# A wait every ten tiles on GpSimd's latest scatter, in the second graph convolution of a GNN kernel

## The edit

In the second convolution, before the gather of tiles 10, 20, ..., 190, GpSimd waits until its latest scatter, that of tile n - 9, has landed. Scatters, gathers, buffers and all other waits stay as they are, and so does the first convolution.

```diff
@@ -1569,7 +1569,7 @@
 
                 ls, clear = phase_sems(name + "_")
 
-                LAG = 8
+                LAG, REST = 8, 10
                 table, w, b_all = (t1, w_2, b2_all) if second else (ta, w_1, b1_all)
                 row = lb("row", [P, R, D], F32)
                 sT = lb("sT", [P, R, P], F32)
@@ -1594,6 +1594,9 @@
                             if n < ET:
                                 if n >= R:
                                     pool.wait_ge(t_ready, n - R + 1)
+                                at = n - 1 - LAG
+                                if second and n % REST == 0 and at >= 0:
+                                    pool.wait_ge(stored[at % R], at // R * 16 + 16)
                                 pool.indirect_dma_start(out=row[:, n % R, :], out_offset=None, in_=table,
                                                         in_offset=bass.IndirectOffsetOnAxis(ap=idx[:, int(second), n:n + 1], axis=0)
                                                         ).then_inc(got[n % R], 16)
```

## The computation

```python
h = jnp.maximum(_layernorm(x, axis=-1), 0.0)
x = x + _L0_gnn_ref(h, ...)                       # HGT layer
h = jnp.maximum(_layernorm(x, axis=-1), 0.0)
x = x + _L1_gnn_ref(h, W1, b1, W2, b2, src, dst)  # two graph convolutions

def _graph_conv(h, src, dst, W, b):
    ones = jnp.ones(src.shape[0], dtype=h.dtype)
    out_deg = jnp.clip(jax.ops.segment_sum(ones, src, num_segments=n), 1.0)
    in_deg = jnp.clip(jax.ops.segment_sum(ones, dst, num_segments=n), 1.0)
    h = h * jax.lax.rsqrt(out_deg)[:, None]
    agg = jax.ops.segment_sum(h[src], dst, num_segments=n)
    agg = agg * jax.lax.rsqrt(in_deg)[:, None]
    return jax.nn.relu(agg @ W + b)
```

## The kernel as it stood

| | before |
|---|---|
| median of 3 runs | 3024.95 us (3024.44 to 3026.71) |
| the profiled execution's own time | 3026.64 us |
| span of its profile | 3024.9 us |
| GpSimd (POOL) busy | 1838.1 us, 61% of the span |
| VectorE (DVE) busy | 2036.7 us, 67% |
| TensorE (PE) busy | 1949.5 us, 64% |
| ScalarE (ACT) busy | 1137.7 us, 38% |
| first gather and last scatter of the second convolution start | 2509.65 us, 3016.8 us |

### Profiler output for the unedited kernel

One profiled execution on the slowest core, in us unless ns is written; L12 is line 12 of the kernel. 1 busy time (PEld: TensorE's weight loads), 2 busy tenths in 40 slices (PEclk: granted clock), 3 DMA queues, 4 the chain that ended last, 5 costly groups with the idle time before them and its releaser, 6 DMA issues. The chain is left out here.

```text
span 3024.9 us, 48868 instructions
## 1 busy us (share of the span) xinstructions
PE 1949.5 (64%) x12706; PEld 1506.4 (50%) x12706; DVE 2036.7 (67%) x6764; ACT 1137.7 (38%) x3211; POOL 1838.1 (61%) x2417
## 2 busy tenths in 40 slices
PE   4620005999999999999999368778757773333332
PEld 1100004888888888888888334445434552222221
DVE  7985556777777777787777677777755554333333
ACT  0000004666656666666665235455442221111111
POOL 0002326777777777787777234545547776777776
PEclk9975557999999999999999678989875555555555
DMA  1006765566565556665565134444434443222222
GB/s 49 0 19 227 251 217 132 154 155 160 153 156 156 153 153 158 157 158 156 152 154 153 41 94 120 123 128 117 128 89 135 131 130 82 71 71 71 71 71 53
DMA packets 400270, 374.38 MB, mean 124 GB/s; under 512 B 60254, under 2 KB 342269, under 8 KB 397032
## 3 DMA queue, kind: packets, MB, share of 16 engines
q1 hardware_dynamic: 360856, 276.76, 33.8%
q0 software_dynamic: 31360, 64.76, 9.5%
q10 hardware_dynamic: 7806, 29.98, 2.4%
HBM read 227.43 MB, written 147.13 MB: 124 GB/s over the span
## 5 line engine op out<-in xcount | busy, mean ns | idle before, releaser
L814 POOL DMA_INDIRECT att_xsd<-xt,ends_i x392 | 403.8, 1030 | 177.8 <-issue 148.7
L1674 DVE TENSOR_TENSOR_SCAN conv_sT<-keep,conv_sT,conv_pT 128x128 f32<-128x128 bf16 x390 | 187.2, 480 | 383.6 <-PE conv_pT L1649 383.1
L1649 PE MATMUL conv_pT<-ident,conv_row 128*128 128x128 f32 x392 | 182.3, 465 | 404.9 <-ACT conv_row L1634 328.0
L1649 PEld LDWEIGHTS conv_pT<-ident,conv_row 128*128 128x128 f32 x392 | 74.3, 190 | 497.7 <-ACT conv_row L1634 384.4
L1008 PE MATMUL att_kvc<-att_hm,w_kv 128*128 128x128 f32 x2352 | 296.1, 276 | 0.0
L1359 POOL TENSOR_TENSOR edge_glm<-edge_gl,edge_mask 128x1536 f32<-128x1536 f32 (+1 forms) x56 | 153.2, 2736 | 213.3 <-PE edge_pc L1450 206.3
L976 ACT ACTIVATE att_nx<-att_nx,att_nnm,att_nrs 128x128 f32<-128x128 f32 x391 | 170.3, 482 | 297.1 <-POOL att_nnm L845 297.1
L1008 PEld LDWEIGHTS att_kvc<-att_hm,w_kv 128*128 128x128 f32 x2352 | 280.0, 193 | 0.0
L952 ACT ACTIVATE att_nhb<-att_nxr 128x128 f32<-128x128 f32 x391 | 168.6, 478 | 277.5 <-DMA att_nxr<-xt 277.5
L1655 PE MATMUL conv_pm<-w,conv_sT 128*128 128x128 f32 x784 | 259.1, 434 | 11.0 <-DVE conv_res L1681 10.6
L1102 DVE TENSOR_TENSOR att_kvm<-att_kvc,att_rel_in 128x1024 f32<-128x1024 f32 x196 | 240.0, 1224 | 31.7 <-PE att_kvc L1021 9.8
(11 more groups left out here) (242 smaller groups left out, 5002.3 us busy)
## 6 DMA issues: line engine op xcount, KB each, us to landing
att_mask_in_t<-type_row SPq DMA_DIRECT2D x196, 192.0 KB
xt<-xr ACTq DMA_DIRECT2D x23, 1224.0 KB
att_nxr<-xt SPq DMA_DIRECT2D x97, 262.0 KB
att_rel_in<-rel_row SPq DMA_DIRECT2D x196, 128.0 KB, 3.4
out_dram<-att_not SPq DMA_DIRECT2D x97, 256.0 KB
ta<-att_nhs SPq DMA_DIRECT2D x97, 256.0 KB
xr<-in_x_dram SPq DMA_DIRECT2D x22, 1088.0 KB, 6.1
xd_rows<-att_xsd SPq DMA_DIRECT2D x196, 65.5 KB, 3.7
```

The lines of the kernel that those rows point to most:

```text
L814: pool.indirect_dma_start(out=xsd[:, v, k, :], out_offset=None, in_=xt, in_offset=bass.IndirectOffsetOnAxis(ap=ends_i[:, n, k:k + 1], axis ...
L1649: nc.tensor.transpose(pT[:, n % 2, 0:P], row[:, n % R], ident[:]).then_inc(t_ready, 1)
L1674: dve.tensor_tensor_scan(sT[:, n % R], keep[:, n * P:(n + 1) * P], pT[:, n % 2, 0:P], before, ALU.mult, ALU.add).then_inc(s_ready, 1)
```

## A guess before measuring

GpSimd was taken to bound the second convolution; 19 added waits at 1.0 to 1.4 us, say 1.3 us, cost 19 to 27 us, likeliest about 24 us, giving 3049 us, range 3042 to 3058 us.

## Measured

Slower: a run takes 1.1% more time than it did.

| | before | after |
|---|---|---|
| median | 3026.58 us (3024.44 to 3027.99, 6 runs) | 3060.51 us (3058.07 to 3061.56, 6 runs) |
| span of the profile | 3024.9 us | 3057.0 us |
| first gather to last scatter of the second convolution, by their starts | 507.1 us | 541.3 us |

The ratio is 1.0111, 95% interval [1.0098, 1.0124]: slower by 33.9 us, which is 1.79 us for each of the 19 waits. The stage of the change grew by 34.2 us (now from 2507.96 to 3049.24 us, before from 2509.65 to 3016.76 us), so the loss lies there.

What follows compares the result with a forecast made beforehand.

Steps and rivals of the forecast that it cites:

- GpSimd sets the pace and can't give a pause back: Second convolution: GpSimd's back-to-back gather and scatter take 2.59 us a tile, without slack, so no wait is given back later.
- a scatter lands 2.3 us after its start: Second convolution's scatters: landing 2.3 us after the start, 2.2 to 3.0 us over 115 of them.
- The wake-up: GpSimd, from the scatter's landing to the waiting gather's start: estimated at 0 to 0.4 us.
- The way to the other side: GpSimd's issues, quicker with a drained queue: 7 us back, 3042 us; near 2985 us if gaps halve; faster given 0.03.

## Review

### Why the direction was right and the size wrong

**What costs the time.** GpSimd bounds the second convolution with 1.98 us of work and two gaps of 0.30 us a tile. The change makes it stand idle 19 times until a scatter just issued has landed and GpSimd has started again: the gather that waits starts about 3.0 us after the scatter's start, and 1.31 us after it in the kernel before. All of the measured 33.9 us is idle time of GpSimd: in the profile, 33.1 us more before the 19 gathers that wait, and 1.44 us before one scatter. It is this and not the wait as such: with the wait moved to the scatter issued one tile earlier, which lands while GpSimd still has the latest scatter to do, the kernel took 3025.82 us, the same as before (0.9998 [0.9988, 1.0008]), and with twice as many waits it took 3092.51 us in its one run, about twice the loss.

**The step "GpSimd sets the pace and can't give a pause back" was right.** The loss per wait was 1.79 us with 19 waits and 1.74 us with 38, and GpSimd's busy time before and after the change is the same within 0.3 us.

**The step "a scatter lands 2.3 us after its start" was right.** It was 2.27 us at the usual pause, 2.75 us at the first and 3.14 us at one other. The Trainium skill, page "DMA: Bandwidth & Descriptors", section "Anatomy of one DMA — SWDGE (gpsimd) path", fits a fixed 2.0 us plus bytes/436e3 to a DMA of this kind, which gives an estimate by that page of 2.15 us for these 64 KB. The trace is near it for the scatters (2.27 us), and not for the gathers of the same size, which landed 3.1 us after their start in the median.

**The wake-up, put at 0 to 0.4 us from the usual gap of 0.30 us, is the step that failed.** It measured 0.75 us at 18 of the 19 pauses. The sum on it had 1.3 us a wait, 24 us and 3049 us in all, 27 us at most by its own terms and 3058 us as the upper end; measured were 1.79 us a wait and 3060.51 us. The gap of 0.30 us stands between two instructions that are both in the queue already. It says nothing of how long GpSimd takes when the queue itself was held. Two smaller terms were not in the sum either: two scatters that landed late (1.4 us together), and 1.44 us of idle time before one scatter.

**What makes it 0.75 us.** The gather at a pause has two waits. It carries one; the other, the one named last in the program, becomes an instruction of its own ahead of it (18 EVENT_SEMAPHORE in GpSimd's queue for the pauses from tile 20 on). In the changed kernel that was the wait on the scatter, so the gather was not yet read when the scatter landed, and 0.50 us passed between the end of the wait and the next record of the queue. With the two waits in the other order, the satisfied one separate and the gather carrying the wait on the scatter, the gather started about 0.25 us after the landing, the usual idle time fell from 2.0 to 1.5 us, and the kernel took 3051.11 us. With the second wait left out at those tiles it took 3051.16 us. Both lie where the prediction looked for the time. The changed kernel shows the same at the pause of tile 10, whose gather has only one wait and carries it: it started 0.26 us after the landing. That a DMA is awaited has no part in it: when GpSimd waited for a ScalarE activation instead, the gather came 0.75 us after the activation's end where that wait was separate, and 0.27 us after it where the gather carried it. The Trainium skill, page "Perfetto Trace Analysis", section "DMA Instruction — SWDGE (GPSIMD)", has the instruction decoded and pushed into a hardware wait queue before it waits for its semaphores; the trace agrees for the carried wait, where only 0.25 us are left to do after the landing. That the 0.50 us are the reading of the gather is what fits all of these runs; no record lies inside them.

**The whole sum.** 19 pauses of 1.21 us (1.51 us of idle time less the usual 0.30 us) are 23.0 us, close to the forecast's 24 us. The separate wait adds 18 times 0.48 us, 8.7 us. The late landings of the scatters awaited at tiles 10 and 110 add 0.5 and 0.9 us, and the gap before one scatter 1.4 us. Together 34.5 us; the stage grew by 34.2 us, with 0.3 us less of busy time.

**The way to the other side**, a drained queue that makes GpSimd's own issues quicker, did not show: the gathers took 977 ns in the mean against 978 ns, the scatters 1006 ns in both, and the gaps between stayed 0.30 us.

**The gap before one scatter, and what is left open.** In each of the kernels whose waits really held GpSimd, the scatter after the pause of tile 60 stood idle for 1.71 to 1.74 us in place of 0.30 us. With the wait on the scatter of one tile earlier it stood idle for 0.70 us, and in the kernel before for the usual 0.30 us. Every scatter has a register move in the queue ahead of it. The move of this scatter and the next such move, in the changed kernel (L1606) and in the kernel before (L1603), first and last start:

```profile
L1606 POOLq MOVE  x2: 29/29/29, 2662.9 to 2666.1; - x2
L1603 POOLq MOVE  x2: 29/29/29, 2644.2 to 2647.3; - x2
```

The two moves are 3.16 us apart in every kernel, also in the one before; in the changed kernel the moves that follow them are 1.03 us apart. So the queue is held up at one place in the program, with or without a pause. In the kernel before, the move runs 11.8 us ahead of its scatter and the hold-up costs nothing; right after a pause the queue has no such lead, and the scatter starts 2.9 us after its move. The moves for the scatters of tiles 95, 138 and 181 have the same 3.16 us in the kernel before, but none of them comes right behind a pause. What holds the queue there is not shown.

### What to carry to other kernels

Before a wait is added to the engine that bounds a stage, price the step from release to start apart from the landing, at a place where that engine really stood waiting before the same kind of instruction; the gap between two back-to-back instructions is not that price. If the wait must be there, see to it that the instruction carries the wait that ends last (here the one named first) or drop those that it implies: that order alone was 9 us of 34 us. A wait on the scatter one tile older, which landed while the engine still had work queued, was free.

### What the runs showed of the hardware that was not expected

- From release to the start of an indirect DMA on GpSimd took 0.75 us with the wait as a separate instruction and about 0.25 us with the wait carried by the DMA, after a landing and after a ScalarE release alike.
- GpSimd's queue is read 11 us and more ahead of its work: with the satisfied wait as the separate one, that wait of 17 ns ran at 2538.5 us, the scatter ahead of it in the program started at 2549.44 us, and the gather behind it at 2551.98 us. The lead hides a hold-up of the queue, and a pause uses the lead up.
- The releaser shown for a gather with two waits was the wrong one in most pauses: in the changed kernel 33.9 us of idle time stand under a transpose that was long done.
